# Moving the products of context values with output weights of a decoder block from the exponentials to the scoring for the maxima

### Which function is being tuned?

```python
    kv_c = kv @ W_kvc
    v = (kv_c @ W_uv).reshape(b, lk, H, HD)        # H = 16, HD = 128, lk = 64
    ...
    attn = jax.nn.softmax(scores, axis=-1)
    out = jnp.einsum('bhqk,bkhd->bqhd', attn, v).reshape(b, lq, H * HD)
    return out @ W_o
```

### What was edited?

All eight products stand in `BESIDE`, at jobs 18, 19, 22, 23, 25, 26, 28 and 30, in the order of heads 0, 1, 4, 6, 7, 2, 3, 5; ScalarE copies them all. Five fillers are left of nine in these places. The loads of weights 4, 6 and 7 are issued ahead of those of 2 and 3; weights 5 stay behind the first quarter of the gate weights. The transfer of the lower rows of `ak1` stands before the wait for the products, and the load of `wdq` behind all eight.

```diff
-          ("values", 3, 0), ("values", 3, 1), ("warm", 0), ("warm", 0),
-          ("warm", 0), ("none",), ("outputs", 0), ("warm", 1), ("outputs", 1), ("warm", 0), ("warm", 0),
-          ("outputs", 2), ("warm", 1), ("outputs", 3), ("warm", 0), ("warm", 0)]
-OUTPUTS_AT = [2, 6, 10, 14]
+          ("values", 3, 0), ("values", 3, 1), ("outputs", 0), ("outputs", 1),
+          ("warm", 0), ("none",), ("outputs", 2), ("outputs", 3), ("warm", 0), ("outputs", 4), ("outputs", 5),
+          ("warm", 0), ("outputs", 6), ("warm", 1), ("outputs", 7), ("warm", 1)]
+OUTPUT_HEADS = [0, 1, 4, 6, 7, 2, 3, 5]
...
             load_wox(0)
             load_wox(1)
+            sp.wait_ge(sems["rope_m"], 12)
+            load_wox(4)
+            sp.wait_ge(sems["rope_l"], 6)
+            load_wox(6)
+            load_wox(7)
             sp.wait_ge(sems["vT_ps"], 2)
             load_wox(2)
             load_wox(3)
             sp.wait_ge(sems["ak_ps"], 4)
             load_ffn(0, (0,))
-            sp.wait_ge(sems["rope_m"], 12)
-            load_wox(4)
             sp.wait_ge(sems["v_ps"], NT)
             load_wox(5)
             load_ffn(0, (1,))
             sp.wait_ge(sems["stack2a"], STACKED)
             sp.wait_ge(sems["stack2b"], STACKED)
-            load_ffn(0, (2,))
-            load_wox(6)
-            load_wox(7)
-            load_ffn(0, (3,))
+            load_ffn(0, (2, 3))
             load("in_wo", (wo_sb[:, :, :], wo.rearrange("(c p) n -> p c n", p=P)))
-            sp.wait_ge(sems["vo_ps"], 5)
             sp.wait_ge(sems["ak"], 4)
             sp.dma_start(ak1[QC - P:P, :], ak1[0:QC - P, :]).then_inc(sems["ak_twice"], 16)
+            sp.wait_ge(sems["vo_ps"], HP)
             load("in_wdq", (wdq_sb[:, :, :].rearrange("p c n -> p (c n)"), wdq))
-            sp.wait_ge(sems["vo_ps"], HP)
...
-            def values_to_outputs(p, b):
-                if p == 0:
+            def values_to_outputs(n, b):
+                p = OUTPUT_HEADS[n]
+                if n == 0:
...
-                reader[b] = ("vo", p + 1)
+                reader[b] = ("vo", n + 1)
...
-                if j in OUTPUTS_AT:
-                    values_to_outputs(4 + OUTPUTS_AT.index(j), 1)
...
-                    copy_out("vo", p + 1, vp[:, p, :], p % 2)
+                    copy_out("vo", n_out + 1, vp[:, OUTPUT_HEADS[n_out], :], n_out % 2)
...
-            def copy_outputs(p):
-                dve.wait_ge(sems["vo_ps"], p + 1)
-                dve.tensor_copy(vp[:, p, :], ps[:, 1, :]).then_inc(sems["vo"], 1)
...
-                if n < 4:
-                    copy_outputs(4 + n)
```

More of the change, by code:

```diff
@@ L1065, in _ @@
                 elif work == "outputs":
-                    p = which[0]
-                    if p == 0:
+                    n_out = which[0]
+                    if n_out == 0:
                         act.wait_ge(sems["kd"], 4)
```

### Where does the old version spend its time?

One profiled execution on the slowest core, in us unless ns is written; L12 is line 12 of the kernel. 1 busy time (PEld: TensorE's weight loads), 2 busy tenths in 40 slices (PEclk: granted clock), 3 DMA queues, 4 the chain that ended last, 5 costly groups with the idle time before them and its releaser, 6 DMA issues.

```text
span 323.4 us, 5150 instructions; the slowest of 8 cores (305.7 to 323.4 us)
## 1 busy us (share of the span) xinstructions
PE 302.0 (93%) x2032; PEld 223.2 (69%) x2032; DVE 242.5 (75%) x360; ACT 165.1 (51%) x207; POOL 111.6 (34%) x101
## 2 busy tenths in 40 slices
PE   6999999999999999699999999898999999797986
PEld 6888988884433333134489998777879999696554
DVE  3598677789755969723546899898976769999993
ACT  1631211212689759486837641453466753577562
POOL 2279000001010039102615795405000575665600
PEclk9798888888888888678888999999999999999999
DMA  6998999569973012776000060440000000000002
GB/s 171 299 302 145 191 235 223 155 178 295 354 233 88 0 66 77 218 227 244 15 2 3 30 229 2 130 132 0 0 3 0 3 2 2 2 0 2 32 3 97
DMA packets 14168, 35.50 MB, mean 110 GB/s; under 512 B 1760, under 2 KB 2656, under 8 KB 12864
## 3 DMA queue, kind: packets, MB, share of 16 engines
q1 hardware_dynamic: 13488, 34.05, 37.7%
q0 software_dynamic: 656, 1.11, 1.2%
HBM read 29.07 MB, written 1.05 MB: 93 GB/s over the span
## 4 chain that ended last, share of the span: by engine, by line
PE 37%; DVE 14%; POOL 3%; ACT 3%; issue 2%; DVEq 0%; ACTq 0%
PE ps L697 7%; PE ps L568 5%; PE ps L599 3%; PE ps L709 3%; PE ps L584 3%; DVE f2s L1459 2%; PE ps L559 2%; PE ps L593 1%; PE ps L592 1%; PE ps L594 1%; PE ps L542 1%; POOL ex L1723 1%; PE ps L737 1%; PE ps L635 1%; PE ps L634 1%
## 5 line engine op out<-in xcount | busy, mean ns | idle before, releaser
L1260 DVE TENSOR_REDUCE negmax<-ps 128x2 f32<-128x1024 f32 x32 | 38.3, 1222 | 7.9 <-PE ps L511 7.8
L957 ACT ACTIVATE pt<-ps 128x1024 f32<-128x1024 f32 x32 | 31.2, 1023 | 12.4 <-PE ps L529 12.3
L529 PEld LDWEIGHTS ps<-qs,ks 98*128 98x128 f32 x64 | 12.8, 227 | 20.6 <-ACT pt L957 14.3
L511 PE MATMUL ps<-ks,qs 96*128 96x512 f32 x64 | 26.3, 497 | 0.0
L529 PE MATMUL ps<-qs,ks 98*128 98x512 f32 x64 | 23.3, 486 | 1.7 <-ACT pt L957 0.9
L1689 POOL DMA_DIRECT2D qs<-rows x4 | 2.3, 588 | 60.9 <-ACT rows L948 60.9
L542 PE MATMUL ps<-pt,vw 128*32 128x512 f32 x128 | 20.8, 729 | 0.0
L1004 ACT ACTIVATE sgate<-sg 128x512 f32<-128x512 f32 x16 | 10.0, 628 | 19.4 <-DVE sg L1409 19.3
L697 PE MATMUL ps<-fqT,up_w 128*128 128x128 bf16 x256 | 16.9, 219 | 3.0 <-DVE hid L1420 3.0
L1698 POOL TENSOR_SCALAR wst<-wst,wthr 128x2048 f32<-128x2048 f32 x4 | 11.9, 2977 | 21.8 <-DVE wthr L1216 21.8
L709 PE MATMUL ps<-had_sb,hid 128*128 128x128 f32 x128 | 17.8, 282 | 1.1 <-ACT hx L1011 1.1
(11 more groups left out here) (202 smaller groups left out, 812.8 us busy)
## 6 DMA issues: line engine op xcount, KB each, us to landing
wox_sb<-in_wox SPq DMA_DIRECT2D x8, 512.0 KB, 10.5
wst<-in_gateT SPq DMA_DIRECT2D x4, 1024.0 KB, 14.8
wst<-in_upT SPq DMA_DIRECT2D x4, 1024.0 KB, 7.4
wst<-in_downT SPq DMA_DIRECT2D x4, 1024.0 KB, 6.6
qs<-parts SPq DMA_DIRECT2D x24, 128.0 KB, 7.3
wuqT_sb<-in_wuqT SPq DMA_DIRECT2D x2, 768.0 KB, 13.6
ks<-parts SPq DMA_DIRECT2D x12, 128.0 KB, 9.4
xcur<-in_x SPq DMA_DIRECT2D x4, 256.0 KB, 4.7
```

The costliest lines, as they stand in the source:

```text
L511: mm = pe.matmul(ps[:, b0 + u, :], qs[0:96, h + u, t * P:(t + 1) * P], ks[0:96, h // 2, :], start=True, stop=True)
L529: mm = pe.matmul(ps[:, b0 + u, :], ks[0:98, pair, kt * P:(kt + 1) * P], qs[0:98, 2 * pair + u, :], start=True, stop=True)
L957: act.activation(pt[j % 8][:, :], ps[:, b0:b0 + 2, :].rearrange("p b q -> p (b q)"), ACT.Exp, scale=SELF_SCALE).then_inc(sems["probs"], 1)
L1260: dve.tensor_reduce(negmax[:, t, h:h + 2], ps[:, b0:b0 + 2, :], AX.X, ALU.max, negate=True).then_inc(sems["smax"], 1)
```

### What were the times without the change?

| what | us |
|---|---|
| timed runs, median of 3 | 312.37 (312.16 to 313.6) |
| profiled execution: span of the slowest core (core 5, mean clock 0.895) | 323.4 |
| profiled execution: span of core 1 (mean clock 0.978) | 308.4 |
| profiled execution: span of core 0 (mean clock 0.983) | 305.7 |
| busy on core 5: TensorE, VectorE, ScalarE, GpSimd | 302.0, 242.5, 165.1, 111.6 |

### Did it help?

Slower: a run takes 0.6% more time than it did.

The kernel after takes 312.84 us (median of 20 runs) against 312.26 us of 20 runs of the kernel before, run in turn; the ratio of the runs to each other is 1.006, with a 95% interval of 1.0032 to 1.0088. It is slower by 0.6%, about 1.9 us, where 0.4% faster was forecast.

What follows compares the result with a forecast made beforehand. VectorE was taken to pace the scoring; ScalarE's wait was to absorb the late start, and only the last two moved products to gain: 312.4 - 1.3 = 311.1 us, range 308.6 to 313.6.

Steps and rivals of the forecast that it cites:

- VectorE's maxima set the pace of the scoring: Scoring: sixteen maxima back to back in 18.60 us, 1.16 us each; job with product, 1.58 us, does not fit under one.
- the scoring would end about 2 us later: End of scoring: net 3.4 us of added TensorE work, about 1.5 us absorbed by waits, so about 2 us later.
- a net 3.4 us were reckoned: TensorE in the scoring: four more products, 4.04 us, less four fillers, by estimate 0.6 us.
- where 1.5 us were reckoned: Scoring: TensorE's 1.21 us wait for VectorE at the end and small waits before it absorb about 1.5 us.
- the way to the other side: Last product waits 2 us for weights and TensorE's clock falls at the exponentials' start: 314 us; slower by over 0.5%: 0.20.
- the first exponential would come some 2.6 us late: Start of exponentials: later scoring, and ScalarE's first magnitudes behind the last copy, make the first exponential some 2.6 us late.
- ScalarE's magnitudes behind the last copy: Before the first exponential: ScalarE's first magnitudes now stand behind the last copy, part of the 2.6 us delay.
- The step that failed: Before exponential 6: first product gave most of ScalarE's 2.17 us wait; without it ScalarE arrives at 91 us as before, gain none.
- the last two of the moved products would bring 1.3 us: Ahead of the second denominators: 2.02 us of products leave, ScalarE waits 1.36 us, VectorE's sums become the limit; about 1.3 us won.
- Late weights: Last product in the scoring: its weights, behind a whole megabyte, come 2 us late; part of the 314 us case, chance 0.20.
- The clock: Start of exponentials: TensorE's clock falls again and ScalarE reaches 91 us late; part of the 314 us case, chance 0.20.

### Why was the prediction wrong?

The main cause: with eight products in it, the scoring for the maxima is paced by TensorE and not by VectorE, and the exponentials begin 3.3 us or more later on every core, while they give back less. With the four products left out of the exponentials and not made anywhere the mean core was 1.8 us faster than before (305.2 against 307.0 us); with them in the scoring, and all eight reading data already there, it was 1.3 us slower than before (308.35 against 307.1 us). So the four cost 3.1 us where they went and had cost 1.8 us where they were, each give or take 0.4 us (the two kernels ran on two chips, whose kernels before agree within 0.1 us).

- That VectorE's maxima set the pace of the scoring, and that a score job with a product doesn't fit under one: right. Before, VectorE ran sixteen maxima in 18.60 us without a gap; after, TensorE ended gaps between them.
- That the scoring would end about 2 us later: too little. It ended 2.6 us later on cores without a wait, 3.1 us later in the mean. TensorE started its last job 3.7 us later on cores without a wait, where a net 3.4 us were reckoned, and the waits took up 1.1 us of it, where 1.5 us were reckoned. The term that was too small is the pair of job and product, which takes 1.67 us and not 1.58: the prediction added a product of 1.01 us to a job measured ahead of a filler (0.57 us), but ahead of a product the job takes 0.67 us. Over the four moved products that is 0.4 us. The wait for the first weights, named only as the way to the other side and placed at the last product, came at the first: TensorE stood still 1.38, 0.86, 0.64 and 0.90 us on four of eight cores.
- That the first exponential would come some 2.6 us late: 3.3 us without a wait for weights, 3.8 us in the mean. The part that was put down to ScalarE's magnitudes behind the last copy, 0.6 us, was right: it is 0.7 us. The copies themselves don't set the pace; on the core read ScalarE waited 1.0 us and more ahead of each product's copy.
- **The step that failed**: that ScalarE's wait of 2.17 us ahead of exponential 6 was mostly the first product's, so that without it ScalarE, back to back from its late start, would reach exponential 6 as early as before. It reached it 2.2 us late in the mean. That wait comes with the fall of TensorE's clock at the start of the exponentials. With the product still there it was 1.5 to 2.2 us on cores whose clock was at half for some 7 us (seven cores: the two of before and five of a kernel before with the new load order alone) and nothing on the two cores of the latter whose clock held there; with no product there it was still 0.6 to 1.5 us under that fall, so that the product added about 0.9 us (1.9 against 1.0 us in the mean) and the fall made the rest. In the kernel after, under the same fall, it was 0.9 to 1.4 us, no less for the late start, as TensorE's scores come as late as ScalarE does. From exponential 0 to 8 the move brought 0.3 us on cores whose clock held (11.6 us against 11.9) and about 1 us on cores with that fall (13.3 to 13.7 us against 14.4 to 14.7), where 2.6 us had to come back.
- That the last two of the moved products would bring 1.3 us, with VectorE's sums as the new limit: right. From exponential 8 to 20 the kernel took 16.1 us instead of 17.3, and TensorE's sum over the exponentials then waited 0.30 us for VectorE. Little changed behind it (180.9 us instead of 180.7 from exponential 28 to the end).

The sum with measured terms, against the eight cores of the kernel with the new load order alone (whose mean core is that of before, 307.2 us): +3.6 - 0.8 - 1.2 - 0.4 = +1.2 us up to exponential 28, and 1.3 us by the spans of 158 cores after and 168 before. The time of the kernel is that of the slowest core, which lost 2.0 us.

The rivals. Late weights: with all eight products reading data already there the mean core was 308.35 us against 308.4, so they explain nothing of the mean that can be measured. For the slowest core it is less clear: 310.2 ± 0.65 us with all data ready, 310.8 ± 0.35 us after, 308.7 ± 0.3 us before, and 310.9 ± 0.5 us with the new load order alone, where a single late load held up one core of the traced run. So loads may have a part in the slowest core's loss, in one kernel or both. The clock: it doesn't keep the late start either. Where it held and no weights were late, exponential 6 came 52.4 us behind the first job after and 49.3 us with the products in their old places, the whole 3.1 us late, and the mean clocks of all counted cores are nearly the same (0.978 and 0.979). Eight fillers in TensorE's waiting time at the start of the exponentials kept the clock up there on all eight cores (exponentials 0 to 8 in 11.8 us), and yet the mean core stayed at 308.5 us, with the fall later on three of them. How much a kernel without any fall would win wasn't tried, and what else widens the gap between the mean and the slowest core (2.4 us after, 1.6 us before) is open.

By the Trainium skill, page "TensorE: Matmul & The Clock Gate", section "HAM oscillation — how this bites in real kernels", a wait for a transfer, if it is long enough, lets TensorE's clock drop, and the work behind the wait starts slow. The traces agree in part: behind a wait of 1.96 us for weights a product group took 1.98 us instead of 1.08, while behind the wait of 1.38 us of the kernel after it took 1.08 us.

### What carries over to other kernels?

Before work is moved into a stage, count that stage's second engine as well: the free time is the waiting time at its end (here 1.21 us for 4.0 us of new work), and every item is priced by the spacing beside its new neighbours. The worth of taking it away is read where the other engine waits, and only after asking what that wait is made of: on cores whose clock held, the 2.17 us ahead of exponential 6 were not there at all, with the product still in place. An engine that starts late wins nothing from a wait for another that starts late with it. The dose matters: with six in the scoring and the first two of the exponentials' four left there, the first exponential came 2 us late instead of 3.8, and the mean core was 1.2 ± 0.5 us faster than before, where all eight were 1.3 us slower; a part of that gain may be a clock that fell less often (0.986 in the mean against 0.980). Where the time is that of the slowest of many cores, a load that is just in time on most of them can be late on one.

### What did the runs show of the hardware that had not been expected?

- The fall of TensorE's clock is not a fixed cost of a place: in one run of one kernel it fell at the start of the exponentials on six of eight cores and not on the two others (2.2 us between the extremes), and with fillers there it came some 10 us later on three cores.
- What a product on TensorE cost the engine that waits for it went by the clock: without the two products ahead of exponential 8 the stretch to it was about 1 us shorter on cores at half clock for some 7 us, and 0.3 us shorter where the clock held.
- A load that was 1.74 us late on one core of eight cost that core 3.0 us, as the clock fell behind the wait. In the timed runs of that kernel the mean of all cores stayed where it was (307.2 against 307.1 us) while the kernel became 0.7% slower.
